# Clearing of the scatter space of a graph layer: one wait made two, and fewer clears and loads ahead of the loop

## The diff under test

Ahead of the loop SyncE clears 21 buckets instead of 30, in three DMAs of seven instead of two of fifteen, and loads tiles of x up to 50 instead of 66; the clears of the last bucket's slots move ahead of the loads of x. The rest of x comes in steps 0 to 10, four tiles a step, and the rest of the buckets in the same steps, seven a step; the extra slots are cleared in two halves, in steps 9 and 10. The wait before step 10 is now for the first 35 buckets (those of the preparation and of steps 0 and 1). All others are awaited before step 16, and a second snapshot of the counts at step 15 tells whether any of those had passed slot 416. Steps 15 and 16 are taken out of the engines' loop over steps.

```diff
-CLEARED = 30
+CLEARED = 21
+FIRST_CLEARED = CLEARED + 14
+X_EARLY = 50
...
+    g.memset(kit.limit[:, PARTS, :], float(FLOOR))
+    last = g.memset(kit.limit[:, PARTS + 1, FIRST_CLEARED:], float(FLOOR))
...
-            for i, (t0, t1) in enumerate(((2 * EARLY, 16), (16, NT - LISTS))):
+            clear_space(sp, kit, 0, NT - 1, 1, 0, 2 * P, kit.tail_cleared[0])
+            clear_space(sp, kit, 0, NT - 1, 1, 2 * P, FLOOR - 2 * P, kit.tail_cleared[0])
+            for i, (t0, t1) in enumerate(((2 * EARLY, 16), (16, X_EARLY))):
                 sp.dma_start(base[:, t0:t1, :], x[t0 * P:t1 * P, :].rearrange("(t p) d -> p t d", p=P)
                              ).then_inc(kit.x_loaded[1 + i], 16)
-            for h in range(0, CLEARED, 15):
-                clear_space(sp, kit, 0, h, 15, FLOOR, MAIN * P - FLOOR)
-            clear_space(sp, kit, 0, NT - 1, 1, 0, 2 * P, kit.tail_cleared[0])
-            clear_space(sp, kit, 0, NT - 1, 1, 2 * P, FLOOR - 2 * P, kit.tail_cleared[0])
+            for h in range(0, CLEARED, 7):
+                clear_space(sp, kit, 0, h, 7, FLOOR, MAIN * P - FLOOR, kit.first_cleared)
...
-                    with engine.Fori(11, 23) as q:
+                    with engine.Fori(11, 15) as q:
                         body(0, 11, q)
+                    for j in (15, 16):
+                        body(0, j, j)
+                    with engine.Fori(17, 23) as q:
+                        body(0, 17, q)
...
-                    if k == 0 and j == 1 and bt == 3:
-                        sp.dma_start(base[:, NT - 4:NT - 1, :], tile_rows(kit.x, NT - 4, 3, P)).then_inc(kit.x_step, 16)
-                    if k == 0 and j == 2 and bt == 3:
-                        sp.wait_ge(kit.x_step, 16 * (q - 1))
-                        hold(kit, sp)
-                        sp.dma_start(base[:, bass.ds(4 * q + (NT - LISTS - 8), 4), :],
-                                     tile_rows(kit.x, 4 * q + (NT - LISTS - 8), 4, P)).then_inc(kit.x_step, 16)
-                    if k == 0 and j == 9 and bt == 3:
+                    if k == 0 and j <= 10 and bt == 3:
+                        wait_if(sp, kit.x_step, 16 * q)
+                        if not isinstance(q, int):
+                            hold(kit, sp)
+                        sp.dma_start(base[:, bass.ds(4 * q + X_EARLY, 4), :],
+                                     tile_rows(kit.x, 4 * q + X_EARLY, 4, P)).then_inc(kit.x_step, 16)
+                    if k == 0 and j == 10 and bt == 1:
+                        sp.dma_start(base[:, NT - 4:NT - 1, :], tile_rows(kit.x, NT - 4, 3, P)).then_inc(kit.x_rest, 16)
                         sp.dma_start(base[0:kit.LAST, NT - 1, :], kit.x[N - kit.LAST:N, :]).then_inc(kit.x_rest, 16)
...
                     if j == 10 and bt == 3:
-                        dve.wait_ge(kit.x_step, 16 * 8)
-                        dve.wait_ge(kit.x_rest, 16)
+                        dve.wait_ge(kit.x_step, 16 * 10)
+                    if j == 15 and bt == 3:
+                        dve.wait_ge(kit.x_step, 16 * 11)
+                        dve.wait_ge(kit.x_rest, 32)
...
-                        part = k if j == 25 and bt == 2 else PARTS if k == 0 and j == 9 and bt == 2 else None
+                        part = (k if j == 25 else PARTS + (j == 15) if k == 0 and j in (9, 15) else None) if bt == 2 else None
...
-                if k == 0 and j < 9:
-                    clear_space(act, kit, 0, 7 * q + CLEARED, 7, FLOOR, MAIN * P - FLOOR)
-                if k == 0 and j == 9:
-                    clear_space(act, kit, 0, 63 + CLEARED, NT - 63 - CLEARED, FLOOR, MAIN * P - FLOOR)
-                    clear_space(act, kit, 0, kit.extra0[0], EXTRA, MAIN * P, P)
-                if k == 0 and j == 11:
+                if k == 0 and j <= 10:
+                    clear_space(act, kit, 0, 7 * q + CLEARED, 7, FLOOR, MAIN * P - FLOOR, kit.first_cleared if j < 2 else None)
+                if k == 0 and j in (9, 10):
+                    clear_space(act, kit, 0, kit.extra0[0] + (j - 9) * (EXTRA // 2), EXTRA // 2, MAIN * P, P)
+                if k == 0 and 11 <= j < 23:
                     clear_space(act, kit, 1, (q - 11) * 8, 8, FLOOR, MAIN * P - FLOOR)
...
                 if k == 0 and j == 10:
-                    pool.wait_ge(kit.space_cleared[0], 16 * 13)
+                    pool.wait_ge(kit.first_cleared, 16 * 5)
+                if k == 0 and j == 16:
+                    pool.wait_ge(kit.space_cleared[0], 16 * 11)
                 if j == 0 and k > 0:
-                    pool.wait_ge(kit.space_cleared[k % 2], 16 * {1: 14, 2: 14, 3: 15}[k])
+                    pool.wait_ge(kit.space_cleared[k % 2], 16 * {1: 14, 2: 12, 3: 15}[k])
```

More of the change, by code:

```diff
@@ L205, in build @@
                 kit.share_bias = sb(edge_ctx, "share_bias", [P, 1])
-                kit.limit = sb(edge_ctx, "limit", [1, PARTS, NT])
+                kit.limit = sb(edge_ctx, "limit", [1, PARTS + 2, NT])
                 kit.edges = sb(edge_ctx, "edges", [P, Q + 1, STEP_RUNS, NFIELD, CH])
@@ L237, in build @@
                 kit.tail_cleared = [sem(f"tail_cleared{i}") for i in range(2)]
+                kit.first_cleared = sem("first_cleared")
                 kit.space_cleared = [sem(f"space_cleared{i}") for i in range(2)]
@@ L554, in spread @@
         before_sum = sb(c, "before_sum", [P, NT], BF16)
-        counts = sb(c, "counts", [1, PARTS + 1, NT])
+        counts = sb(c, "counts", [1, PARTS + 2, NT])
         worst = sb(c, "worst", [1, 1])
@@ L561, in spread @@
         extra_rows = sb(c, "extra_rows", [P, 2 * ROWLEN])
-        bad = sb(c, "bad", [1, 2 * PARTS + 1, NT])
+        bad = sb(c, "bad", [1, 2 * PARTS + 2, NT])
         rank_bank = [ps(f"rank_ps{i}", [P, 2 * D]) for i in range(2)]
@@ L846, in _ @@
             steps(dve, body)
-            dve.wait_ge(counts_kept, PARTS + 1)
+            dve.wait_ge(counts_kept, PARTS + 2)
             dve.wait_ge(agg_done, (PARTS - 1) * ITEMS)
@@ L853, in _ @@
             vec.tensor_scalar(bad[:, 0:PARTS, 0:NT - 1], counts[:, 0:PARTS, 0:NT - 1], float(FLOOR), None, ALU.is_lt)
-            vec.tensor_scalar(bad[:, 2 * PARTS, :], counts[:, PARTS, :], float(FLOOR), None, ALU.is_gt)
-            st.wait(vec.tensor_tensor(bad[:, PARTS:2 * PARTS, :], counts[:, 0:PARTS, :], kit.limit[:], ALU.is_gt))
+            st.wait(vec.tensor_tensor(bad[:, PARTS:, :], counts[:], kit.limit[:], ALU.is_gt))
             st.wait(vec.tensor_reduce(worst[:], bad[:].rearrange("o a h -> o (a h)"), op=ALU.max, axis=AX.X))
@@ L930, in sum_copy @@
                 act.activation(before_sum[:], rank_ps[bt % 2][:, BATCH, :], ACT.Identity, bias=kit.share_bias[:],
-                               scale=(kit.share_scale[:] if part in (None, PARTS) else 0.0)).then_inc(sum_ready, 1)
+                               scale=(kit.share_scale[:] if part in (None, PARTS, PARTS + 1) else 0.0)).then_inc(sum_ready, 1)
             def next_fields(q, g):
```

## What the kernel has to compute

```python
h = layernorm(x) @ W
msgs = h[edge_col] * edge_val[:, None]          # edge_col = dst, sorted
agg = segment_sum(msgs, edge_row, 12500)        # edge_row = src, not sorted
x = x + agg + bias
# then x + ffn(layernorm(x)) on the 6249 nodes that a router ranks highest
```

## Baseline

| | before |
|---|---|
| median of three runs | 2926.59 us (2926.38 to 2934.46) |
| profiled execution | 2935.62 us, span 2933.9 us |
| busy PE, DVE, ACT, POOL | 85%, 65%, 38%, 64% of the span |
| DMA | 705.16 MB, mean 240 GB/s over the span |
| granted clock, mean | 0.943 |
| scatters, L1018 | x1664, 1599.1 us busy |

### Profiler output for the unedited kernel

How to read it: one execution, slowest core, us unless ns; L and a number is a source line. 1 busy time by engine, 2 the same in 40 slices (tenths; PEclk the granted TensorE clock), 3 DMA queues, 4 the chain that set the end, 5 groups by cost and what they waited for, 6 DMA issues and landing times. The chain is left out here.

```text
span 2933.9 us, 51042 instructions
## 1 busy us (share of the span) xinstructions
PE 2496.6 (85%) x12659; PEld 2035.9 (69%) x12659; DVE 1895.3 (65%) x4128; ACT 1126.3 (38%) x3300; POOL 1885.8 (64%) x1854
## 2 busy tenths in 40 slices
PE   2777677767999899799999979999997799539997
PEld 1555455555788778688877768888776688429996
DVE  2556456545677666577776657677665599866664
ACT  2556465543344334444434444444443022122221
POOL 0667576677677767777777777777777155542443
PEclk7899899999999999999999999999999899759999
DMA  9688777898989999689988878889886799721222
GB/s 284 190 254 252 205 238 229 241 246 245 291 285 286 290 266 277 223 291 286 286 286 274 269 228 277 290 282 284 282 269 213 260 348 353 279 96 31 43 45 38
DMA packets 313367, 705.16 MB, mean 240 GB/s; under 512 B 45323, under 2 KB 158620, under 8 KB 312970
## 3 DMA queue, kind: packets, MB, share of 16 engines
q1 hardware_dynamic: 173610, 402.30, 47.6%
q0 software_dynamic: 89264, 231.89, 23.2%
q10 hardware_dynamic: 50405, 69.95, 8.3%
HBM read 378.97 MB, written 325.00 MB: 240 GB/s over the span
## 5 line engine op out<-in xcount | busy, mean ns | idle before, releaser
L1018 POOL DMA_INDIRECT space<-msg,put_row x1664 | 1599.1, 961 | 667.2 <-issue 420.1
L887 PE MATMUL msg_ps<-window,pick 128*128 128x256 f32 x3328 | 820.0, 390 | 123.6 <-ACT msg L949 101.7
L887 PEld LDWEIGHTS msg_ps<-window,pick 128*128 128x128 f32 x3328 | 640.6, 195 | 241.1 <-ACT msg L949 110.5
L897 PE MATMUL agg_ps<-held_rows,hot 128*128 128x256 f32 x2940 | 714.8, 390 | 26.4 <-DVE base L758 25.7
L949 ACT ACTIVATE msg<-msg_ps,cur 128x256 f32<-128x256 f32 x1664 | 648.9, 476 | 0.2 <-PE msg_ps L887 0.2
L897 PEld LDWEIGHTS agg_ps<-held_rows,hot 128*128 128x128 f32 x2940 | 541.3, 192 | 97.3 <-DVE base L758 15.7
L930 ACT ACTIVATE before_sum<-rank_ps,share_bias,share_scale 128x98 bf16<-128x98 f32 x412 | 178.2, 432 | 957.1 <-PE rank_ps L873 951.6
L791 DVE TENSOR_TENSOR found<-rank_ps,home 128x392 f32<-128x392 f32 x416 | 233.9, 562 | 256.3 <-ACT before_sum L930 255.1
L736 DVE TENSOR_TENSOR pick<-rel,known_ps 128x1024 f32<-128x1024 bf16 x208 | 252.7, 1215 | 126.3 <-DMA rel<-rel_rows 125.0
L799 DVE SCALAR_TENSOR_TENSOR put_row<-edges,rank 128x4 int32<-128x4 f32 x416 | 67.2, 162 | 326.9 <-DMA space<-msg,put_row 308.2
L748 DVE TENSOR_TENSOR hot<-held_rows,known_ps 128x640 f32<-128x640 f32 x294 | 239.2, 814 | 20.8 <-DMA held_rows<-space 19.4
(11 more groups left out here) (206 smaller groups left out, 2479.8 us busy)
## 6 DMA issues: line engine op xcount, KB each, us to landing
held_rows<-space SPq DMA_DIRECT2D x360, 642.5 KB, 6.8
rel<-rel_rows SPq DMA_DIRECT2D x208, 256.0 KB, 5.7
window<-h_rows SPq DMA_DIRECT2D x208, 128.0 KB
space<-msg,put_row POOLq DMA_INDIRECT x1664
space<-zero ACTq DMA_DIRECT2D x12, 1799.0 KB
more_rows<-space SPq DMA_DIRECT2D x32, 642.5 KB, 6.4
space<-zero ACTq DMA_DIRECT2D x4, 3598.0 KB, 47.0
space<-zero ACTq DMA_DIRECT2D x9, 1574.1 KB, 10.7
```

Source lines behind the costliest of these rows:

```text
L887: last = t_.matmul(msg_ps[half][:, i, :], lhsT=pick[:, g, e0:e0 + P], rhs=window[:, g, :], start=True, stop=True)
L897: last = t_.matmul(agg_ps[ring % 2][:, 0, :], lhsT=hot[:, ring % 2, m, :], rhs=data[:, m, 0:D], start=(m == 0), stop=(m == MAIN - 1))
L1018: pool.indirect_dma_start(out=space[k % 2], out_offset=bass.IndirectOffsetOnAxis(ap=put_row[:, bt, kk:kk + 1], axis=0), in_=msg[:, bt, kk, ...
```

## Expected

The prediction took data movement that holds up GpSimd and the loop's start as the bound. It summed 10 us (start) + 18 us (wait) - 3 us (moved bytes, code) = 25 us, giving 2901 us, range 2886 to 2914.

## Measured

The edit hardly moved the run time (-0.43%).

| | before | after |
|---|---|---|
| median on one chip | 2926.73 us (2922.13 to 2934.67) | 2915.66 us (2911.56 to 2919.75) |
| ratio, 95% interval | | 0.9957 (0.9946 to 0.9968) |
| profiled execution, span | 2935.62, 2933.9 us | 2912.11, 2910.4 us |
| first scatter; first of step 10; first of step 16 | 85.3; 327.3; 452.9 us | 70.8; 286.1; 433.3 us |

The kernel is 11.1 us faster; 25 us were forecast.

The account below looks back on a forecast made before the run.

Parts of the forecast that it names:

- the moved bytes: In the loop: 4.17 MB moved there from the preparation meet loads and stores of the next steps; 2 us taken off.
- the earlier start: In the preparation: 14 us less issue time on SyncE, of which ScalarE's last stores leave 10 us as gain.
- the wait: Before step 10: GpSimd's 25.3 us stop for the clears should vanish, counted as 18 us gained.
- 1 us for code: In the loop: steps taken out of it and the second snapshot, a price no row gives; 1 us taken off.
- true loss: At step 10: of the 25.3 us stop only the 18 us that VectorE loses waiting for scatters count.
- The reason given for the rest: Behind the stall at step 10: GpSimd makes good what exceeds 18 us, being busier there, 30.4 of 40 us.
- kept as a shift: Everything behind the preparation and step 10 should keep the whole gain of 25 us.
- The strongest other way: Steps 10 to 16: DMA engines bind the loop, backlog costs what the stall cost, loads arrive late; about 2930 us.

## Looking back

### Why the prediction was wrong: the moved bytes were priced at 2 us and cost as much as the early start gave

**The main cause.** The change gains 11.1 us (ratio 0.9957, 0.9946 to 0.9968), and that is what the split wait gains: with that alone, and the preparation as before, the ratio was 0.9947 (0.993 to 0.9964), 15.9 us. The smaller preparation alone, with one wait, gave a ratio of 0.9992 (0.9977 to 1.0007), although its first scatter came 12.9 us earlier than in the trace of before. The start is paid back by the 4.17 MB that it moves into the loop: up to the start of part 1, the change moves 4.1 MB more behind its first scatter than the split wait alone does, and takes 17.0 us more for it.

**Which step failed.** The forecast was 10 us from the earlier start, plus 18 us from the wait, less 2 us for the moved bytes and 1 us for code. The failed step is the price of the bytes. The forecast saw full DMA engines ahead of the wait (share 0.97), but took the lower share of the steps behind it (0.81) as room. Around step 10 there is none: in the change the busy share is 0.99, 0.98 and 0.95 in three stretches that follow each other (264 to 345 us), as without the wait the next steps' loads meet the same full engines. Between the trace of the split wait alone and two of the change, the change is 9.6 to 10.8 us ahead at the first scatter and 3.1 to 7.3 us behind at step 16: 13.9 to 16.9 us for bytes that were priced at 2.

**How the price shows.** By the diff some 3.5 of the 4.17 MB come in steps 9 and 10 (nine buckets and some eleven tiles of x), and there the start is lost. Steps 9 to 12 take 22, 28, 31 and 23 us in the change, and its DMAs move 286, 255, 225 and 237 GB/s in them. The same four steps with the split wait alone (us, PE, PEld, DVE, ACT, POOL, PEclk, DMA share, GB/s):

```profile
274.00:294.00 20.00, 15.02 (x79) 11.50 (x78) 12.30 (x32) 12.75 (x37) 15.02 (x16) 1.00 0.89 252
294.00:322.00 28.00, 17.09 (x80) 13.02 (x80) 12.50 (x32) 12.59 (x36) 15.36 (x16) 0.88 1.08 263
322.00:343.00 21.00, 16.86 (x88) 12.91 (x87) 13.91 (x36) 12.83 (x37) 15.78 (x17) 1.00 0.79 212
343.00:366.00 23.00, 16.23 (x77) 12.45 (x76) 12.56 (x31) 12.69 (x36) 15.23 (x17) 0.93 0.80 237
```

Length times GB/s gives 25.9 MB in 104 us for the change and 22.3 MB in 92 us with the split wait alone: 3.6 MB more, and 12 us more. Over all of part 0, from the first scatter to the start of part 1, it is 142.0 MB in 582.1 us against 137.9 MB in 565.1 us, both at 244 GB/s. TensorE does not set the length of these steps: in step 11 it is busy 17.4 of 31 us in the change, and 16.9 of 21 us with the split wait alone.

All three queues share the engines. From 286 to 346 us of the change (DMA queues: packets, MB, share of 16 engines; q10 is ScalarE's, with the clears, q0 GpSimd's scatters, q1 SyncE's, with the loads):

```profile
q10 hardware_dynamic: 5188, 6.85, 46.3%
q0 software_dynamic: 1584, 4.34, 27.2%
q1 hardware_dynamic: 2778, 3.16, 22.6%
```

These sum to 96%, nearly half of it clears. With the split wait alone the shares are much the same there (43.6%, 26.7% and 23.5%), since the clears of the extra slots are in both; what differs is how long it lasts, and the wait of VectorE for the run loads, 17.0 us in the change and 7.5 us with the split wait alone. The timeline of the change shows the waits one by one:

```profile
302.09 1.22 DVE L745 TENSOR_TENSOR pick<-rel,known_ps 128x1024 f32<-128x1024 bf16 x1 [7.67 <-DMA rel<-rel_rows]
307.91 0.96 POOL L1029 DMA_INDIRECT space<-msg,put_row  x1 [6.92 <-ACT msg L959]
...
332.84 1.22 DVE L745 TENSOR_TENSOR pick<-rel,known_ps 128x1024 f32<-128x1024 bf16 x1 [9.29 <-DMA rel<-rel_rows]
```

A run's load lands late, VectorE builds `pick` late, TensorE and ScalarE make the messages late, and the scatters, one every 1.26 us when nothing holds them, stand still. The Trainium skill says in "DMA: Bandwidth & Descriptors", section "Issuing engines are not separate DMA queues", that DMAs started by different engines run on the same 16 DMA engines and interleave; the three shares above agree.

**The wait.** It was read rightly: its 25.3 us go, and of the 18 us counted as true loss 15.9 us were measured with the split wait alone (10.5 to 20.4 us by the interval). The reason given for the rest, that GpSimd makes it good behind the stall, is only part of what happened: in the trace of before steps 10 to 13 do run at full pace, 20.2 to 20.3 us each, but with the split wait alone step 10 takes 27.8 us, 7.6 us more, while a run load is awaited for 7.5 us. Behind the wait of before the engines had run half empty (busy share 0.40 from 327 to 347 us).

**The start.** The mechanism was right and the size too: SyncE's issue no longer sets the end of the preparation, which comes 8.9 us earlier and is then set behind ScalarE's stores, as the forecast had it. The first scatter comes 14.5 us earlier than in the trace of before, and 9.6 to 10.8 us earlier than in that of the split wait alone, whose preparation is the one of before; the rest belongs to the execution. The forecast that all this would be kept as a shift held from part 1 on (the first scatter of step 28 is 20.2 us ahead of the trace of before, that of step 100 24.4 us), but not across steps 10 to 13, where this lead fell from 41.2 to 18.4 us.

**The strongest other way** that the forecast named, a loop bound by the DMA engines in which loads arrive late, is what happened to the start's half of the sum. It was wrong for the wait's half.

**Not mainly the bunch of extra clears.** The 3.7 MB of extra slots are cleared in steps 9 and 10 too, right where the lead is lost. Spread over steps 1 to 14 they gave a ratio of 0.9946 (0.9929 to 0.9963), moved to steps 17 to 22 one of 0.9931 (0.9904 to 0.9958), neither apart from that of the change; in the traces the lead then shrinks in the steps that hold them. By these ratios the bunching costs 3 to 8 us if anything; the intervals allow nothing at all, and also more than that. With 4.14 MB of further clears put into the loop, and nothing started earlier, the split wait's gain turned into a loss (1.0036, 1.0023 to 1.0048); but there ScalarE also stood for 13.5 us over the issue of one of them, so that this run shows that such bytes cost time and not how much the change's own cost.

**What stays open.** How much of the price is due to the moved loads of x and how much to the moved clears was not tried apart. The loads of x stand on SyncE's queue among the run loads, where they can hold these up by their place as well as by their bytes; the last one, issued at 290.7 us, took 17.4 us to land.

### What to carry to other kernels

Work that is moved from a stage bound by the DMA engines into a loop is free only if the loop's engines have room in the very steps that take it; look at the share step by step, and at the steps that a wait now empties and the change will fill. A share below 1 is not yet room: with the clears of the extra slots moved to steps of share 0.83, 3.5 MB still took 8.6 us. A plain first estimate is the moved bytes over the loop's own rate, here 4.17 MB at 244 GB/s, 17 us, against 14 to 17 us in the traces. A wait for transfers can hide that the engines are full: count what taking it away gives only after its bytes have been set against the loads of the next steps. When two parts of a change meet on the same resource, price each alone, since their gains need not add.

### What the runs showed of the hardware

Issuing a DMA is not always short for the engine that issues it. ScalarE issued most clears in 0.3 to 0.7 us, but in the run with 4.14 MB of further clears it was held 13.5 us over one of 1.15 MB that stood behind two others of 4.84 MB in all, and VectorE waited 14.5 us for its next result. SyncE took 47 us to issue four clears in the preparation before, one of them 20.3 us by itself. Such a hold is taken from the computing of the engine that issues.
